# Loading expert tiles with transposing DMAs instead of transposing them on TensorE

## The chip, the cores and the metric

The kernel runs on one core of a Trainium2 chip. The metric is the device time in microseconds (us) of the whole program. The engines are PE (TensorE), DVE (VectorE), ACT (ScalarE), POOL (GpSimd) and SP (SyncE). SP computes nothing here. It issues DMAs, waits and reads registers.

## The reference

The input x has 16 x 256 = 4096 tokens of 128 features in float32. It is normalized, and the result is x plus a linear attention plus a mixture of experts, both of the normalized rows:

```
xn = layernorm(x)
out = x + attention(xn) + experts(xn)
# experts: 8 of them, each token goes to its best 2
logits = xn @ router_w.T ; probs = softmax(logits)
top_w, top_idx = top_k(probs, 2) ; top_w /= sum(top_w)
h = relu(xn @ w1[e].T + b1[e])          # 128 -> 512
y = h @ w2[e].T + b2[e]                 # 512 -> 128
experts(xn) = sum over the 2 chosen e of top_w * y
```

The attention has 16 heads of 8 features with an exponential feature map and no softmax over tokens. It plays no part in the change.

## The kernel before

**Stages.** First, rows of x are normalized and split into a high and a low float16 half (xs), turned on PE into xT, and routed. Each of the 2 x 4096 (token, expert) pairs gets a slot number. POOL scatters the rows of xs (256 values of float16 and 8 more, of which the first two hold the pair's number as an int32) into slot_dram, where the rows of an expert lie together. Meanwhile PE, ACT and DVE compute the attention. Then comes the expert loop over NT = 72 tiles of 128 slots. Its outputs y are scattered by POOL to y_dram, by pair number. At the end SP loads y_dram, ACT and DVE weigh and add the two parts, and SP stores the result.

**Loads.** SP's `load_tiles` (lines 329 to 335) is called 18 times, once for each round of four tiles. It reads four row numbers into registers (`reg_load`). For each tile u of the round it waits until the load of tile u of the round before has landed (not in the first round), then issues one DMA of 128 rows x 264 float16 from slot_dram into xg[:, t, :]. xg holds all 72 tiles, so SP never waits for a buffer. Line 342 then waits for all scatters of y, and line 348 loads them.

**The expert loop.** Per tile t:

- DVE copies the weight set of the tile's expert (`fetch_set`, line 739), three tiles ahead.
- ACT writes the bias b1 into a PSUM bank (`seed`, line 458), two tiles ahead.
- PE transposes the two halves of the tile in xg into PSUM (`slots`, lines 961 to 968), two tiles ahead. ACT copies them to xgT in SBUF (`rows`, line 450). xgT has two buffers.
- PE runs 12 matmuls of layer 1 (`layer1`) one tile ahead: 4 chunks by high x high, high x low, low x high.
- ACT takes relu in float16 (`hidden`, line 464) and DVE the low part (`low`, line 743).
- PE runs 1 matmul for the bias b2 and 12 of layer 2 (`layer2`). The last four need DVE's low part.
- ACT evicts y (`output`, line 470) into one of four buffers yb, once the scatter of tile t - 4 has landed. POOL scatters it (line 294), with the pair numbers in xg as the index.

PE's matmuls all carry line 783 in the profile, which is that of the helper `mm`. The order on every engine is fixed by the program: on PE slots(t + 2), layer1(t + 1), layer2(t); on ACT seed(t + 2), rows(t + 2), hidden(t + 1), output(t); on DVE fetch_set(t + 3), low(t + 1). A loop over rounds has four tiles written out, so each engine passes a loop turn once in four tiles. There DVE also reads the next registers.

Of the kernel before, what the change touches and what calls it, by code (L numbers as in the profile page):

```python
# [21 lines left out]
F16 = mybir.dt.float16  # L22
BF16 = mybir.dt.bfloat16
I32 = mybir.dt.int32
# [3 lines left out]
ACT = mybir.ActivationFunctionType  # L28
AX = mybir.AxisListType
ds = bass.ds  # L30

P = 128
C = 128
HEADS, HD = 16, 8
E, F = 8, 512
FC = F // P
# [5 lines left out]
def build(nc, x, wq, wk, wqT, wkT, wvT, woT, bq, bk, bv, bo, R, rwT, w1T, b1, w2T, b2, out):  # L42
# [19 lines left out]
    with ExitStack() as ctx:  # L62
        def sb(name, shape, dt=F32):
            return ctx.enter_context(nc.sbuf_tensor(name, shape, dt))
# [7 lines left out]
        xin = sb("xin", [P, NJ, C])  # L72
        xs = sb("xs", [P, NJ, RW], F16)
        xT = sb("xT", [P, 2, T], F16)
        xg = sb("xg", [P, NT, RW], F16)

        WSET = 4 * F + C + 2 * FC
        wset_ints = sb("wsets", [P, E * WSET], I16)
# [5 lines left out]
        wraw = sb("wraw", [P, E * F])  # L84
        wraw2 = sb("wraw2", [P, E * F])

        early = xg[:, :, :].rearrange("p t c -> p (t c)")
        b1_raw = early[:, 0:2 * E * FC].bitcast(F32).rearrange("p (e f) -> p e f", e=E)
        b2_raw = early[:, 2048:4096].bitcast(F32).rearrange("p (e f) -> p e f", e=E)
        b2_hi = early[:, 5120:6144].rearrange("p (e f) -> p e f", e=E)  # L90
# [82 lines left out]
        hidden_bank = [bank[i] for i in (2, 3, 6, 7)]  # L173

        free2 = xT[:, :, :].rearrange("p s n -> p (s n)")
        xgT = free2[:, 0:4 * P].rearrange("p (b s n) -> p b s n", b=2, s=2)
        hh = free2[:, 1024:1024 + 2 * F].rearrange("p (b f) -> p b f", b=2)
        hl = free2[:, 2048:2048 + 2 * F].rearrange("p (b f) -> p b f", b=2)
        yb = free2[:, 3072:3072 + 8 * C].bitcast(F32).rearrange("p (b c) -> p b c", b=4)
# [28 lines left out]
        def _(po):  # L208
# [78 lines left out]
            for t in range(NT):  # L287
                if t >= 4:

                    po.wait_ge(scatter_in[t % 4], t // 4 * 16)  # L290
                    po.sem_inc(S["y_free"], 1)

                po.wait_ge(S["y_out"], t + 1)
                po.indirect_dma_start(out=y_dram, out_offset=bass.IndirectOffsetOnAxis(ap=xg[:, t, 2 * C:2 * C + 2].bitcast(I32), axis=0),  # L294
                                      in_=yb[:, t % 4, :], in_offset=None).then_inc(scatter_in[t % 4], 16)


        @block.sync
        def _(sp):
            for i in range(4):  # L300
                sp.dma_start(xin[:, i * XQ:(i + 1) * XQ, :],
                             x_rows[i * XQ * P:(i + 1) * XQ * P].rearrange("(j p) c -> p j c", p=P)).then_inc(x_in[i], 16)

            for dst, src in ((bqk[:, 0:1], bq), (bqk[:, 1:2], bk), (bv_bc[:, :], bv.partition_broadcast(P)),
                             (bo_bc[:, :], bo.partition_broadcast(P)), (b1_raw, b1),
                             (b2_raw[0:1, :, :], b2), (b2_raw[32:33, :, :], b2)):
                sp.dma_start(dst, src).then_inc(S["biases_in"], 16)
            sp.dma_start(wraw[:, :], w1T).then_inc(S["w1_in"], 16)
            sp.dma_start(wraw2[:, :], w2T).then_inc(S["w2_in"], 16)

            sp.wait_ge(S["consts"], at["pads"])
            sp.dma_start(slot_dram[E * REGION:].rearrange("(u p) c -> p u c", p=P), pads[:, E:, :]).then_inc(S["padded"], 16)

            sp.wait_ge(S["pads_known"], 1)
            pad_regs = [ctx.enter_context(sp.register(f"pad{i}")) for i in range(4)]
            for half in range(2):
                sp.reg_load(pad_regs, pad_row[0:1, half * 4:half * 4 + 4])
                for i in range(4):
                    row = sp.snap(pad_regs[i], min_val=0, max_val=E * REGION - P)
                    sp.dma_start(slot_dram[ds(row, P)], pads[:, half * 4 + i, :]).then_inc(S["padded"], 16)  # L320

            sp.wait_ge(S["experts_known"], 1)
            sp.wait_ge(S["biases_split"], 1)
            sp.wait_ge(S["padded"], 16 * (E + 1))
            for u in range(4):
                sp.wait_ge(place_in[u], 16 * (2 * NJ // 4))
            row_regs = [ctx.enter_context(sp.register(f"row{i}")) for i in range(4)]

            def load_tiles(r, first=False):
                sp.reg_load(row_regs, row_i[0:1, ds(r * 4 + 1, 4)])  # L330
                for u in range(4):
                    row = sp.snap(row_regs[u], min_val=0, max_val=E * REGION + (E - 1) * P)
                    if not first:
                        sp.wait_ge(rows_in[u], r * 16)
                    sp.dma_start(xg[:, ds(r * 4 + u, 1), :].rearrange("p a c -> p (a c)"), slot_dram[ds(row, P)]).then_inc(rows_in[u], 16)

            load_tiles(0, first=True)
            with sp.Fori(1, NT // 4) as r:
                load_tiles(r)

            for i in range(4):
                sp.wait_ge(scatter_in[i], 16 * (NT // 4))

            sp.wait_ge(S["w_lo"], 2 * NG)
            for g in range(NG):
                for k, dst in ((0, wraw), (1, wraw2)):
                    rows = y_dram[k * T + g * GN:k * T + (g + 1) * GN]
                    sp.dma_start(dst[:, g * GN:(g + 1) * GN].rearrange("p (j c) -> p j c", c=C),  # L348
                                 rows.rearrange("(j p) c -> p j c", p=P)).then_inc(y_in[g], 16)
            for g in range(NG):  # L350
                sp.wait_ge(S["summed"], g + 1)
                sp.dma_start(out_rows[g * GN:(g + 1) * GN].rearrange("(j p) c -> p j c", p=P),
                             xin[:, g * GT:(g + 1) * GT, :]).then_inc(S["stored"], 16)
            sp.wait_ge(S["stored"], 16 * NG)
# [3 lines left out]
        def _(ac):  # L358
# [86 lines left out]
            ac.activation(ex2[:, :], d2[:, :], ACT.Exp, scale=1.0 / RS).then_inc(S["exp_out"], 1)  # L445


            def rows(t, b):
                ac.wait_ge(S["slots_tr"], t + 1)
                ac.activation(xgT[:, b, :, :].rearrange("p s c -> p (s c)"), bank[b][:, 0:P].bitcast(F16),  # L450
                              ACT.Copy).then_inc(S["slots_ready"], 1)

            def seed(t, u, first=False):

                ac.wait_ge(S["set_ready"], t + 1)
# [15 lines left out]

            attended(NG - 1)
            seed(0, 0, first=True)
            rows(0, 0)
            rows(1, 1)
            seed(1, 1, first=True)
            hidden(0, 0)
            for t in range(4):
                seed(t + 2, (t + 2) % 4, first=(t < 2))
                rows(t + 2, t % 2)  # L480
                hidden(t + 1, (t + 1) % 4)
                output(t, t, wait_free=False)
            with ac.Fori(1, NT // 4 - 1) as r:
                for u in range(4):
                    seed(r * 4 + u + 2, (u + 2) % 4)
                    rows(r * 4 + u + 2, u % 2)
                    hidden(r * 4 + u + 1, (u + 1) % 4)
                    output(r * 4 + u, u)
            for t in range(NT - 4, NT):
                if t + 2 < NT:  # L490
                    seed(t + 2, (t + 2) % 4)
                    rows(t + 2, t % 2)
                if t + 1 < NT:
                    hidden(t + 1, (t + 1) % 4)
                output(t, t % 4)
# [10 lines left out]
        def _(ve):  # L506
# [246 lines left out]
            e = load_experts(0)  # L753
            fetch_set(0, 0, e[1], wait_used=False)

            ve.wait_ge(rows_in[0], 16)
            fetch_set(1, 1, e[2], wait_used=False)
            fetch_set(2, 2, e[3], wait_used=False)
            low(0, 0)
# [21 lines left out]
        def _(pe):  # L781
            def mm(o, l, r, start=False, stop=False):
                return pe.matmul(o, l, r, start=start, stop=stop, skip_group_check=True)  # L783
# [174 lines left out]
            pe_group(NG - 1, last=True)  # L958


            def slots(t, u):

                b = u % 2
                pe.wait_ge(rows_in[u], (t - u) * 4 + 16)
                o = bank[b][:, 0:P].bitcast(F16)
                for s in range(2):
                    m = pe.transpose(o[:, s * P:(s + 1) * P], xg[:, ds(t, 1), s * C:(s + 1) * C].rearrange("p a c -> p (a c)"), id16[:, :])  # L967
                m.then_inc(S["slots_tr"], 1)

            def layer1(t, u):  # L970
                pe.wait_ge(S["slots_ready"], t + 1)
                pe.wait_ge(S["seeded"], t + 1)
                for c in range(FC):
                    o = hidden_bank[u][:, c * P:(c + 1) * P]
                    h, l = (wset[u][:, s * F + c * P:s * F + (c + 1) * P] for s in range(2))
                    mm(o, h, xgT[:, u % 2, 0, :])
                    mm(o, h, xgT[:, u % 2, 1, :])
                    m = mm(o, l, xgT[:, u % 2, 0, :], stop=(c == FC - 1))
                m.then_inc(S["h_ready"], 1)

            def layer2(t, u, first=False):
# [15 lines left out]
            def four_tiles(r, first=False, last=False):  # L997
                for u in range(4):
                    t = r * 4 + u
                    if not (last and u >= 2):  # L1000
                        slots(t + 2, (u + 2) % 4)
                    if not (last and u == 3):
                        layer1(t + 1, (u + 1) % 4)
                    layer2(t, u, first=(first and u < 2))
# [12 lines left out]

            pe.wait_ge(S["acc_ready"], NG)
            set_banks(hidden_bank[2:])
            slots(0, 0)  # L1020
            slots(1, 1)
            layer1(0, 0)
            four_tiles(0, first=True)
            with pe.Fori(1, NT // 4 - 1) as r:
# [31 lines left out]
```

## Time and profile before

| | |
|---|---|
| time before, median of 3 runs | 291.41 us (291.25 to 291.55) |
| time of the profiled execution | 290.56 us |
| its span, first to last instruction | 288.8 us |
| instructions | 8222 |
| mean granted TensorE clock | 0.937 |
| PE busy | 206.2 us, 2757 matmuls and transposes |
| DVE / ACT / POOL busy | 201.4 / 184.0 / 147.6 us |

Times in the profile count from the start of the span. PE's matmuls are pipelined, so one instruction's duration (about 220 ns) is longer than the distance between two starts. PEld is PE's weight load, which runs beside the matmul before. ACT's instructions overlap in the same way, so one goes by the distances of starts. DMA share is the mean busy share of the 16 DMA engines. SPq is SP's queue: its rows are issues of DMAs, and their duration is the time the issue holds the queue, not that of the transfer.

### The profile page before, as it was taken

Reading aid. Unit: us, or ns where it says so; the run is one execution under the profiler, and the core shown is the slowest. Engines: PE = TensorE matmul, PEld = TensorE weight load, DVE = VectorE, ACT = ScalarE, POOL = GpSimd, SP = SyncE. Lnnn points to the kernel's source line nnn. Section 1 sums busy time; section 2 is a strip of 40 time slices with the busy share of each in tenths; the row PEclk is TensorE's granted clock in tenths of the full one; section 3 lists DMA queues with packets and bytes.
Section 4 is the critical chain, followed back from the end, with each engine's and each line's share of the span. In section 5 each row is a group of like instructions: output and inputs, shape, how many; then the busy total and the mean of one; then the engine's idle time right before and its main releaser. Section 6 shows DMA issues by size and latency. Waiting matters only on the chain.

```text
span 288.8 us, 8222 instructions
## 1 busy us (share of the span) xinstructions
PE 206.2 (71%) x2757; PEld 185.2 (64%) x2757; DVE 201.4 (70%) x567; ACT 184.0 (64%) x432; POOL 147.6 (51%) x176
## 2 busy tenths in 40 slices
PE   0152232287966999998669999999999999993000
PEld 0152132165855888886369999999999999992000
DVE  3686857602796665568668888888888888881594
ACT  1775761016532454454069999999999999992472
POOL 4154777777787775000007656565656566564000
PEclk9999999999997999999669999999999999999555
DMA  7994111141111111132223434421111111111999
GB/s 201 310 401 132 46 53 47 40 131 47 49 47 57 47 47 46 48 75 65 61 67 102 111 99 116 120 74 45 37 45 36 36 45 45 36 45 50 288 291 284
DMA packets 35924, 28.34 MB, mean 98 GB/s; under 512 B 4802, under 2 KB 33474, under 8 KB 35652
## 3 DMA queue, kind: packets, MB, share of 16 engines
q1 hardware_dynamic: 30404, 18.69, 23.9%
q0 software_dynamic: 4352, 9.05, 9.2%
q10 hardware_dynamic: 1152, 0.40, 0.6%
q8 instruction: 7, 0.11, 0.2%
q14 instruction: 9, 0.07, 0.1%
HBM read 15.91 MB, written 12.22 MB: 97 GB/s over the span
## 4 chain that ended last, share of the span: by engine, by line
PE 27%; POOL 21%; issue 18%; ACT 12%; DVE 12%; DMA 4%; SPq 3%; DVEq 1%; POOLq 0%; ACTq 0%
PE bank L783 23%; POOL y_dram L294 21%; ACT xn L377 4%; SPq L348 3%; PE bank L795 2%; DMA wraw<-y_dram 2%; ACT xs L380 2%; PE bank L923 2%; DMA xin<-in_x 2%; ACT bank L458 1%; ACT xT L464 1%; DVE st L523 1%; DVE att L666 1%; DMA y_dram<-xT,xg 1%; ACT xT L450 1%
## 5 line engine op out<-in xcount | busy, mean ns | idle before, releaser
L294 POOL DMA_INDIRECT y_dram<-xT,xg x72 | 70.4, 978 | 77.7 <-ACT xT L470 75.0
L255 POOL DMA_INDIRECT slot_dram<-xs,slot_i x64 | 64.5, 1008 | 26.8 <-issue 13.1
L743 DVE SCALAR_TENSOR_TENSOR xT<-bank,xT 128x512 f16<-128x512 f32 x72 | 49.5, 687 | 13.8 <-ACT xT L464 13.5
L783 PE MATMUL bank<-xT,xs 128*128 128x128 f16 x648 | 45.6, 221 | 0.0
L783 PE MATMUL bank<-xs,xT 128*128 128x128 f16 x648 | 45.1, 219 | 0.1
L739 DVE COPY xs<-wsets 128x2184 int16 x54 | 39.9, 740 | 6.5 <-issue 6.4
L464 ACT ACTIVATE xT<-bank 128x512 f16<-128x512 f32 x72 | 43.1, 598 | 1.3 <-PE bank L783 1.2
L783 PEld LDWEIGHTS bank<-xT,xs 128*128 128x128 f16 x648 | 38.6, 99 | 0.3
L783 PEld LDWEIGHTS bank<-xs,xT 128*128 128x128 f16 x648 | 38.4, 98 | 0.4 <-DVE xT L743 0.3
L783 PE MATMUL bank<-xT 128*128 128x128 f16 x432 | 30.8, 222 | 3.1 <-ACT xT L450 3.1
L458 ACT ACTIVATE bank<-xs 128x512 f32<-128x512 f32 x54 | 32.2, 596 | 0.3
L795 PE MATMUL bank<-id,xs 128*128 128x128 f16 x64 | 8.1, 306 | 33.6 <-ACT xs L380 18.1
L783 PEld LDWEIGHTS bank<-xT 128*128 128x128 f16 x432 | 26.3, 100 | 3.3 <-ACT xT L450 3.3
L795 PEld LDWEIGHTS bank<-id,xs 128*128 128x128 f16 x64 | 6.4, 140 | 33.9 <-ACT xs L380 18.4
L450 ACT ACTIVATE xT<-bank 128x256 f16<-128x256 f16 x72 | 26.8, 373 | 0.0
L415 ACT ACTIVATE xn<-bank,bqk 128x512 f32<-128x512 f32 x16 | 11.0, 688 | 18.8 <-PE bank L783 18.5
L470 ACT ACTIVATE xT<-bank 128x128 f32<-128x128 f32 x72 | 20.2, 280 | 4.4 <-PE bank L783 4.2
L967 PE MATMUL bank<-id,xg 128*128 128x128 f16 x144 | 21.3, 225 | 0.6
L419 ACT ACTIVATE xn<-bank,bpq 128x512 f32<-128x512 f32 x8 | 5.5, 688 | 22.9 <-PE bank L783 22.9
L783 PE MATMUL bank<-xT,WH 128*128 (+1 forms) x48 | 15.8, 413 | 2.4 <-ACT xn L415 2.4
L501 ACT ACTIVATE wraw<-wraw,gate 128x128 f32<-128x128 f32 x32 | 10.2, 390 | 10.8 <-DMA wraw<-y_dram 10.8
L629 DVE TENSOR_TENSOR att<-bank,bv_bc 128x512 f32<-128x512 f32 x8 | 5.5, 690 | 14.8 <-PE bank L783 14.7
(149 smaller groups left out, 414.2 us busy)
## 6 DMA issues: line engine op xcount, KB each, us to landing
xg<-slot_dram SPq DMA_DIRECT2D x72, 66.0 KB
wraw<-y_dram SPq DMA_DIRECT2D x16, 256.0 KB, 5.3
xin<-in_x SPq DMA_DIRECT2D x4, 512.0 KB, 7.3
wraw<-in_w1T SPq DMA_DIRECT2D x1, 2048.0 KB, 8.4
wraw<-in_w2T SPq DMA_DIRECT2D x1, 2048.0 KB, 13.7
out<-xin SPq DMA_DIRECT2D x8, 256.0 KB, 4.4
y_dram<-xT,xg POOLq DMA_INDIRECT x72, 2.2
slot_dram<-xs,slot_i POOLq DMA_INDIRECT x64, 2.3
```

What stands on the lines that cost most here:

```text
L255: po.indirect_dma_start(out=slot_dram, out_offset=bass.IndirectOffsetOnAxis(ap=slot_i[:, k, j:j + 1], axis=0), in_=xs[:, j, :], in_offset= ...
L294: po.indirect_dma_start(out=y_dram, out_offset=bass.IndirectOffsetOnAxis(ap=xg[:, t, 2 * C:2 * C + 2].bitcast(I32), axis=0), in_=yb[:, t % ...
L377: last = ac.activation(xn[:, b, i, :], xin[:, j, :], ACT.Identity, scale=rstd[:, j:j + 1], bias=shift[:, j:j + 1])
L450: ac.activation(xgT[:, b, :, :].rearrange("p s c -> p (s c)"), bank[b][:, 0:P].bitcast(F16), ACT.Copy).then_inc(S["slots_ready"], 1)
L458: ac.activation(hidden_bank[u][:, :].rearrange("p (f n) -> p f n", f=FC), wset[u][:, WSET - 2 * FC:].bitcast(F32).unsqueeze(2).to_broadcas ...
L464: ac.activation(hh[:, u % 2, :], hidden_bank[u][:, :], ACT.Relu).then_inc(S["hh_ready"], 1)
L470: ac.activation(yb[:, u, :], bank[4 + u % 2][:, 0:C], ACT.Copy, scale=1.0 / (WS * WS)).then_inc(S["y_out"], 1)
L739: ve.tensor_copy(wset[u].bitcast(I16), wset_ints[:, ds(e, WSET)]).then_inc(S["set_ready"], 1)
L743: ve.scalar_tensor_tensor(hl[:, u % 2, :], hidden_bank[u][:, :], 0.0, hh[:, u % 2, :], ALU.max, ALU.subtract).then_inc(S["hl_ready"], 1)
L783: return pe.matmul(o, l, r, start=start, stop=stop, skip_group_check=True)
L795: last = pe.transpose(o[:, to:to + P], xs[:, ds(g * GT + j, 1), s * C:(s + 1) * C].rearrange("p a c -> p (a c)"), id16[:, :])
L967: m = pe.transpose(o[:, s * P:(s + 1) * P], xg[:, ds(t, 1), s * C:(s + 1) * C].rearrange("p a c -> p (a c)"), id16[:, :])
```

## The change

The tile goes from slot_dram to SBUF already transposed: a transposing DMA puts the two 128 x 128 halves of the tile into xgT, which now holds all 72 tiles. The two float16 that hold the pair number don't pass through it. A second, small DMA per tile loads them into slot_ids, from where POOL's scatter takes its index. Both DMAs of a tile raise the same semaphore, so whoever needs the tile waits for both. `slots` on PE and `rows` on ACT go with all their calls, and `layer1` waits for the loads instead of ACT. The early biases and padding rows that lay in xg now lie in the same place of xgT.

```
@@ -72,7 +72,8 @@
-        xg = sb("xg", [P, NT, RW], F16)
+        xgT = sb("xgT", [P, NT, 2, P], F16)
+        slot_ids = sb("slot_ids", [P, NT, 2], F16)
...
-        xgT = free2[:, 0:4 * P].rearrange("p (b s n) -> p b s n", b=2, s=2)
...
-                po.indirect_dma_start(out=y_dram, out_offset=bass.IndirectOffsetOnAxis(ap=xg[:, t, 2 * C:2 * C + 2].bitcast(I32), axis=0),
+                po.indirect_dma_start(out=y_dram, out_offset=bass.IndirectOffsetOnAxis(ap=slot_ids[:, t, :].bitcast(I32), axis=0),
...
@@ -331,8 +331,10 @@
                     if not first:
-                        sp.wait_ge(rows_in[u], r * 16)
-                    sp.dma_start(xg[:, ds(r * 4 + u, 1), :].rearrange("p a c -> p (a c)"), slot_dram[ds(row, P)]).then_inc(rows_in[u], 16)
+                        sp.wait_ge(rows_in[u], r * 32)
+                    sp.dma_start_transpose(xgT[:, ds(r * 4 + u, 1), :, :].rearrange("p a s n -> p (a s) n"),
+                                           slot_dram[ds(row, P), 0:2 * C]).then_inc(rows_in[u], 16)
+                    sp.dma_start(slot_ids[:, ds(r * 4 + u, 1), :].rearrange("p a c -> p (a c)"), slot_dram[ds(row, P), 2 * C:2 * C + 2]).then_inc(rows_in[u], 16)
...
-            def rows(t, b):
-                ac.wait_ge(S["slots_tr"], t + 1)
-                ac.activation(xgT[:, b, :, :].rearrange("p s c -> p (s c)"), bank[b][:, 0:P].bitcast(F16),
-                              ACT.Copy).then_inc(S["slots_ready"], 1)
-
...
-            ve.wait_ge(rows_in[0], 16)
+            ve.wait_ge(rows_in[0], 32)
...
-            def slots(t, u):
-
-                b = u % 2
-                pe.wait_ge(rows_in[u], (t - u) * 4 + 16)
-                o = bank[b][:, 0:P].bitcast(F16)
-                for s in range(2):
-                    m = pe.transpose(o[:, s * P:(s + 1) * P], xg[:, ds(t, 1), s * C:(s + 1) * C].rearrange("p a c -> p (a c)"), id16[:, :])
-                m.then_inc(S["slots_tr"], 1)
-
             def layer1(t, u):
-                pe.wait_ge(S["slots_ready"], t + 1)
+                pe.wait_ge(rows_in[u], (t - u) * 8 + 32)
                 pe.wait_ge(S["seeded"], t + 1)
+                hi, lo = (xgT[:, ds(t, 1), s, :].rearrange("p a n -> p (a n)") for s in range(2))
                 for c in range(FC):
                     o = hidden_bank[u][:, c * P:(c + 1) * P]
                     h, l = (wset[u][:, s * F + c * P:s * F + (c + 1) * P] for s in range(2))
-                    mm(o, h, xgT[:, u % 2, 0, :])
-                    mm(o, h, xgT[:, u % 2, 1, :])
-                    m = mm(o, l, xgT[:, u % 2, 0, :], stop=(c == FC - 1))
+                    mm(o, h, hi)
+                    mm(o, h, lo)
+                    m = mm(o, l, hi, stop=(c == FC - 1))
                 m.then_inc(S["h_ready"], 1)
```

## Rows read from the trace of the kernel before

**Rows 1.** The page: engines over the whole span.

```profile
PE 206.2 (71%) x2757; PEld 185.2 (64%) x2757; DVE 201.4 (70%) x567; ACT 184.0 (64%) x432; POOL 147.6 (51%) x176
```

**Rows 2.** Windows: stretch, its length, busy us of each engine, clock, DMA share, GB/s.

```profile
core 0: us, PE busy (x) PEld busy (x) DVE busy (x) ACT busy (x) POOL busy (x), PEclk, DMA share, GB/s
140.00:155.00 15.00, 11.13 (x135) 10.03 (x134) 9.77 (x19) 8.05 (x20) 3.14 (x3) 0.67 0.33 76
155.00:265.00 110.00, 106.81 (x1822) 102.95 (x1819) 89.38 (x134) 103.01 (x269) 67.30 (x70) 1.00 0.22 65
265.00:289.00 24.00, 0.00 (x0) 0.00 (x0) 14.12 (x40) 10.22 (x32) 0.00 (x0) 0.52 0.98 263
```

**Rows 3.** Timeline of PE's weight loads, one tile: start us, us, what, how many.

```profile
201.18 0.15 PEld L967 LDWEIGHTS bank<-id,xg 128*128 x2
201.29 0.71 PEld L783 LDWEIGHTS bank<-xT,xs 128*128 128x128 f16 x12
201.96 0.10 PEld L783 LDWEIGHTS bank<-xs,ones 128*128 128x128 f16 x1
202.02 0.71 PEld L783 LDWEIGHTS bank<-xs,xT 128*128 128x128 f16 x12
202.69 0.15 PEld L967 LDWEIGHTS bank<-id,xg 128*128 x2
```

**Rows 4.** Timeline of ACT in the same tile.

```profile
201.69 0.59 ACT L458 ACTIVATE bank<-xs 128x512 f32<-128x512 f32 x1
202.21 0.37 ACT L450 ACTIVATE xT<-bank 128x256 f16<-128x256 f16 x1
202.47 0.59 ACT L464 ACTIVATE xT<-bank 128x512 f16<-128x512 f32 x1
203.02 0.28 ACT L470 ACTIVATE xT<-bank 128x128 f32<-128x128 f32 x1
```

**Rows 5.** Timeline of DVE after a loop turn; in brackets its idle time before.

```profile
200.84 0.80 DVE L739 COPY xs<-wsets 128x2184 int16 x1 [0.41 <-issue]
201.56 0.67 DVE L743 SCALAR_TENSOR_TENSOR xT<-bank,xT 128x512 f16<-128x512 f32 x1
202.16 0.71 DVE L739 COPY xT<-wsets 128x2184 int16 x1
```

**Rows 6.** The chain that ended last: two scatters, 32 tiles apart.

```profile
168.20 0.96 POOL y_dram L294
...
219.29 0.96 POOL y_dram L294
```

**Rows 7.** SP's tile loads: ns min/median/max of an issue, first and last start.

```profile
L335 SPq DMA_DIRECT2D xg<-slot_dram x72: 342/342/1330, 118.6 to 190.3; - x72
```

**Rows 8.** Waits of SP's queue: us in total, times, longest.

```profile
SPq L342 <- DMA y_dram<-xT,xg: 74.7, 1, 74.7
```

**Rows 9.** Timeline of PE: the first layer 1.

```profile
146.72 1.46 PE L783 MATMUL bank<-xT 128*128 128x128 f16 x12 [3.08 <-ACT xT L450]
```

**Rows 10.** Timelines of PE and SP at the loop's end.

```profile
259.83 0.83 PE L783 MATMUL bank<-xT,xs 128*128 128x128 f16 x12
...
265.62 5.41 SPq L348 DMA_DIRECT2D wraw<-y_dram  x8
```

**Rows 11.** Line 335 in narrow windows: one round's first and fourth issue, the next first.

```profile
L335 SPq DMA_DIRECT2D xg<-slot_dram x1: 342/342/342, 184.2 to 184.2; - x1
...
L335 SPq DMA_DIRECT2D xg<-slot_dram x1: 342/342/342, 186.2 to 186.2; - x1
...
L335 SPq DMA_DIRECT2D xg<-slot_dram x1: 342/342/342, 188.2 to 188.2; - x1
```

**Rows 12.** The page: scatters of y, busy and mean ns; KB each, us to landing.

```profile
L294 POOL DMA_INDIRECT y_dram<-xT,xg x72 | 70.4, 978 | 77.7 <-ACT xT L470 75.0
...
y_dram<-xT,xg POOLq DMA_INDIRECT x72, 2.2
```

**Rows 13.** Line 335 in the first round, which has no waits.

```profile
L335 SPq DMA_DIRECT2D xg<-slot_dram x4: 346/356/370, 118.6 to 120.2; - x4
```

**Rows 14.** SP's loads of y, issues.

```profile
L348 SPq DMA_DIRECT2D wraw<-y_dram x16: 388/755/1254, 265.6 to 277.3; - x16
```

More of the change, by code:

```diff
@@ L85, in build @@
         wraw2 = sb("wraw2", [P, E * F])
-        early = xg[:, :, :].rearrange("p t c -> p (t c)")
+        early = xgT[:, :, :, :].rearrange("p t s n -> p (t s n)")
         b1_raw = early[:, 0:2 * E * FC].bitcast(F32).rearrange("p (e f) -> p e f", e=E)
@@ L473, in _ @@
             seed(0, 0, first=True)
-            rows(0, 0)
-            rows(1, 1)
             seed(1, 1, first=True)
@@ L479, in _ @@
                 seed(t + 2, (t + 2) % 4, first=(t < 2))
-                rows(t + 2, t % 2)
                 hidden(t + 1, (t + 1) % 4)
@@ L485, in _ @@
                     seed(r * 4 + u + 2, (u + 2) % 4)
-                    rows(r * 4 + u + 2, u % 2)
                     hidden(r * 4 + u + 1, (u + 1) % 4)
@@ L491, in _ @@
                     seed(t + 2, (t + 2) % 4)
-                    rows(t + 2, t % 2)
                 if t + 1 < NT:
@@ L999, in four_tiles @@
                     t = r * 4 + u
-                    if not (last and u >= 2):
-                        slots(t + 2, (u + 2) % 4)
                     if not (last and u == 3):
@@ L1019, in _ @@
             set_banks(hidden_bank[2:])
-            slots(0, 0)
-            slots(1, 1)
             layer1(0, 0)
```

## The prediction

> **What bounds the kernel now.** I read the page first, then the stretches of time, then single tiles of the expert loop, and last SP's queue, which does no arithmetic and hardly appears on the page. The page [rows 1] shows four engines busy between 51% and 71% of the span. That says little, because the stages have different limits. The table by stretches [rows 2] is what to look at: from 155 to 265 us, the expert loop, PE is busy 106.8 of 110 us and ACT 103.0, while DVE has 89.4 and POOL 67.3. The last 24 us are data transfer at a DMA share of 0.98, and PE does nothing there. The change touches only the expert loop and the loads that feed it.
>
> Inside a tile PE is full. The two transposes of one tile begin at 201.18 us and those of the next at 202.69 [rows 3]: 1.51 us for 2 transposes, 12 matmuls of layer 1, 1 of the bias and 12 of layer 2, so 27 instructions at 0.0559 us, with no gap. ACT is nearly as full: seed, rows, hidden, output begin at 201.69, 202.21, 202.47 and 203.02 [rows 4], and the next seed must follow. DVE needs 0.72 us from a set's copy to the low part and 0.60 us back to the next copy when nothing holds it up, 1.32 us for a tile, and 0.41 us more once in four tiles [rows 5]. A round of four tiles, read from the scatters in the chain, takes (219.29 - 168.20) / 8 = 6.39 us [rows 6]. That is 4 x 1.51 and 0.35 at the loop's turn.
>
> The loads are not in sight in that balance, and the reader should see why. All 72 tiles have their own place in xg, so SP runs ahead: its first load is issued at 118.6 us and its last at 190.3 [rows 7]. Then SP waits 74.7 us for the scatters [rows 8]. PE begins layer 1 of tile 0 at 146.7 us [rows 9] and layer 1 of tile 71 at 259.8 [rows 10]. So the loads have 28 us of lead at the start and 69 us at the end. The load queue takes (71.7 - 2.0) / 17 = 4.10 us for a round of four, where the 2.0 us is the way from the first to the fourth issue of a round [rows 11]. Only 0.342 us of each step is the issue itself [rows 7].
>
> **The change, part by part.** *PE.* Per tile two of 27 instructions go: 0.112 us, 72 times, 8.0 us. The round falls to 6.39 - 0.45 = 5.94 us. *ACT.* The step from rows to hidden, 0.26 us of 1.51 [rows 4], goes, which leaves 1.25 us. ACT is no bound afterwards. It is priced at nothing, since PE's 1.40 us cover it. *DVE.* It keeps 4 x 1.32 + 0.41 = 5.69 us for a round, 0.25 us under PE's new round. It takes none of PE's gain, but only just: a DVE 5% slower would be even with PE. *POOL.* The scatter keeps its 0.98 us issue [rows 12]; its index comes from another tile and costs the same. A scatter lands 2.2 us after its issue, and the output buffer is wanted again four tiles later (5.9 us), so 2.7 us are spare. If the loads delay a scatter by less, nobody waits. All this is worth 8.0 us, if the tiles arrive in time.
>
> *SP.* This is where the change adds. Each tile has two DMAs instead of one. The second reads 4 bytes from each of 128 rows. Its price is that of one more issue with a register address and no wait ahead of it. The first round of loads has no waits: its four issues begin at 118.6 to 120.2 us, 0.53 us apart [rows 13]. The transposing load itself holds the queue for an unknown time T in place of 0.342 us. Then the round of the load queue is 4.10 + 4 x 0.53 + 4 x (T - 0.34) = 4.86 + 4T. The small load of tile 71 is issued 17 such rounds, three steps of 0.86 + T, one T and 0.2 us after 118.6, and lands 2.2 us later (taken from the scatters; the loads' own landing is not shown). The sum is 118.6 + 82.6 + 2.6 + 0.2 + 2.2 + 72T = 206.2 + 72T. Layer 1 of tile 71 now waits for both DMAs of the tile, so a late small load is as bad as a late tile.
>
> From the start of that layer 1 to the end of the span there are 288.8 - 259.8 = 29.0 us, and 1.8 us from the span to the time (290.56). Neither changes: after the last tile come its two layers, the scatter, SP's loads of y from 265.6 us [rows 10] and the stores.
>
> What T is, no row shows. Bounds from below: 0.342 us, if the queue does nothing more than for a plain copy. Bounds from above: SP's longest issue on this very line, 1.330 us [rows 7]; the longest load of y, 1.254 us [rows 14]; and POOL's issue of a scatter, 0.978 us in the mean [rows 12], which takes an address for each of 128 rows. A transposing load has to hand out rows in two halves to columns, more than a plain copy, so I put it near the dear rows and take their mean, (0.978 + 1.254 + 1.330) / 3 = 1.19 us. The round is then 9.6 us, or 2.40 a tile, against 1.49 at which PE could go. Tile t lands at about 122.2 + 2.40t and PE asks at 146.7 + 1.49t: the lead is used up at tile 27, near 187 us. From there the loop goes at the pace of SP. PE's saved 8.0 us, ACT's and POOL's spare time all turn into waiting. The last pair lands at 206.2 + 72 x 1.19 = 291.9 us.
>
> A PE that idles 0.9 us in every tile may also lose clock. From 140 to 155 us, the stretch with PE's pauses ahead of the loop, it was busy 11.1 of 15 us and the granted clock averaged 0.67, so part of it ran at the lower of the two levels, 1.2 GHz [rows 2]. While the loop waits for loads, this is covered. Uncovered are the last 38 matmuls, which at half clock would cost 2 us more at most; I take 1. Sum: 291.9 + 29.0 + 1.8 + 1 = 323.7; I say 323. The profiled run of before is 0.85 us under the median of its runs (291.41), which is less than my rounding of T.
>
> The page "VectorE: DVE Perf Modes" of the Trainium skill, section "The three transpose paths", gives a DMA transpose of 128x128 two-byte elements 1309 ns and TensorE's 390 ns, so it speaks against the change. No row here shows such a DMA. With 1.31 us as T for the whole tile the sum would be 332.3 instead of 323.7. With that figure for each of a tile's two blocks, T = 2.62, it would be 426.
>
> **The rivals.** *A: the transposing load stays hidden and the kernel gets faster.* This is the other side. For it speaks that a plain issue takes 0.342 us and SP has 28 us of lead. It decides at one point: 206.2 + 72T must stay under the 251.8 us at which the shorter loop wants tile 71, so T under 0.63 us. Then PE's 8.0 us are all gained: 282.5 us. Up to T = 0.74 the kernel is still not slower. Against it: T may be barely twice a plain issue's, since the second load has already eaten 2.1 us a round. "Advanced Engine Details and Errata" of the Trainium skill, section "X-Bar Transpose (TRN2)", says that transpose DMAs are as fast as regular ones. No row here shows one. With T = 0.342 its sum is rival A's 282.5.
>
> *B: each tile costs like two transposes.* If the load is worked off block by block, or if the DMA engines and not the queue's issue set the pace, T is at least twice the 0.978 us of the dearest regular issue, 1.96 us, and the time is 206.2 + 141.1 + 31.8 = 379 us. For it speaks that the tile has two halves of 128x128. Against it, the DMA share is only 0.22 in the loop [rows 2] and a tile is 64 KB.
>
> *C: nearly nothing changes,* because the late loads eat just what PE saves: T between 0.74 and 0.76 us. This is a narrow place between A and the forecast.
>
> **How the numbers follow.** Forecast, the load queue sets the end with T between 0.86 and 1.58 us: chance 0.80; 300 to 352 us, by 206.2 + 72T + 31.8. Rival A 0.13. Rival C 0.02. Between C and 300 us 0.01. Rival B and everything above 352 us 0.04. The range 300 to 352 is thus the forecast's own; it holds the three dear rows (308 to 334 us) with room for an issue a quarter longer. Slower by over 0.2%, about what can be told from no change here: 0.80 + 0.01 + 0.04 = 0.85. Within 0.2%: 0.02. Faster: 0.13.
>
> **What the profile after would show.** SP's issues at the tile load with a mean near 1.2 us, alternating with short ones; the last near 289 us instead of 190.3; SP's wait for the scatters gone from 74.7 us to some 5. The loop from tile 27 on at 2.4 us a tile, PE waiting for DMA before layer 1, and in the first tiles a round of 5.9 us at full clock, which shows that PE's saving is real. ACT at 1.25 us a tile in that first part. The prediction is wrong if the issue takes under 0.74 us, if several transposing loads overlap behind a short issue, or if their transfers last longer than the issue and pile up.

## The result: slower, 325.08 us against 291.33

The changed kernel takes 325.08 us in the median of four runs (324.47 to 325.23), the kernel before 291.33 us (291.22 to 291.55) beside it. The ratio is 1.1153, with a 95% interval of 1.112 to 1.1186. The forecast was 323 us with a range of 300 to 352.

The page of the kernel after. The engines' line answers to [rows 1]: PE and ACT have fewer instructions than before (PE is busy as long as before all the same), and all engines are idle for longer.

```profile
PE 207.4 (64%) x2613; PEld 180.6 (56%) x2613; DVE 202.4 (63%) x567; ACT 171.5 (53%) x360; POOL 166.5 (51%) x176
```

The table by stretches of the kernel after, with the columns of [rows 2].

```profile
core 0: us, PE busy (x) PEld busy (x) DVE busy (x) ACT busy (x) POOL busy (x), PEclk, DMA share, GB/s
170.00:180.00 10.00, 9.88 (x172) 9.45 (x169) 9.12 (x14) 9.04 (x22) 7.21 (x7) 1.00 0.33 77
180.00:190.00 10.00, 8.77 (x144) 7.97 (x141) 8.51 (x13) 8.18 (x20) 6.31 (x6) 1.00 0.29 67
190.00:200.00 10.00, 6.57 (x100) 5.75 (x100) 5.89 (x10) 6.06 (x14) 5.75 (x5) 1.00 0.26 56
230.00:260.00 30.00, 20.67 (x315) 18.45 (x315) 16.20 (x24) 16.70 (x37) 16.11 (x13) 0.99 0.26 57
```

The reader should compare the counts of PE's instructions. Until 180 us PE gets through 172 in 10 us. From 190 us it gets through 100, that is 4 tiles of 25, or 2.5 us a tile, and every other engine drops with it. No engine is full any more, and the DMA engines, at 0.26, are not either.

SP's queue in the kernel after shows why. This timeline covers one round: start, duration of the issue, what. It answers to [rows 11].

```profile
245.72 1.18 SPq L335 DMA_TRANSPOSE xgT<-slot_dram  x1
247.22 0.36 SPq L337 DMA_DIRECT2D slot_ids<-slot_dram  x1
247.83 1.20 SPq L335 DMA_TRANSPOSE xgT<-slot_dram  x1
249.25 0.39 SPq L337 DMA_DIRECT2D slot_ids<-slot_dram  x1
249.88 1.18 SPq L335 DMA_TRANSPOSE xgT<-slot_dram  x1
251.28 0.41 SPq L337 DMA_DIRECT2D slot_ids<-slot_dram  x1
251.92 1.17 SPq L335 DMA_TRANSPOSE xgT<-slot_dram  x1
253.31 0.41 SPq L337 DMA_DIRECT2D slot_ids<-slot_dram  x1
255.32 1.18 SPq L335 DMA_TRANSPOSE xgT<-slot_dram  x1
```

From 245.72 to 255.32 a round takes 9.60 us, against 4.0 before. A transposing load holds the queue for 1.18 us, a plain one held it for 0.34. The eight issues hold it for 6.3 of the 9.6 us. The other 3.3 us lie between them, where SP reads registers, works out addresses and turns its loop. The whole queue, one line each for the two loads, answering to [rows 7]:

```profile
L335 SPq DMA_TRANSPOSE xgT<-slot_dram x72: 1167/1182/2066, 118.6 to 290.4; - x72
...
L337 SPq DMA_DIRECT2D slot_ids<-slot_dram x72: 354/406/994, 120.1 to 291.8; - x72
```

The last tile load is issued at 290.4 us instead of 190.3. The waits of the kernel after from 150 us on: who waited, for whom, us in total, times, longest.

```profile
PEld bank L775 <- issue: 38.7, 43, 2.1
ACT xT L461 <- PE bank L775: 36.0, 42, 2.5
PE bank L775 <- DMA slot_ids<-slot_dram: 32.2, 41, 1.9
```

The end of the loop, PE's last layer 1 in the timeline of the kernel after, answering to [rows 10]:

```profile
293.47 0.84 PE L775 MATMUL bank<-xgT,xs 128*128 128x128 f16 x12 [0.42 <-DMA slot_ids<-slot_dram]
```

SP's one wait for the scatters, answering to [rows 8]:

```profile
SPq L344 <- DMA y_dram<-xT,slot_ids: 6.8, 1, 6.8
```

Layer 1 of tile 71 begins at 293.47 us, 1.7 us after the issue of that tile's small load at 291.8, and names it as what it waited for. SP's spare time at the loop's end has shrunk from 74.7 to 6.8 us, which is little more than the last tile's own way through the layers and the scatter.

### The profile page after: what moved, and what is told of

The parts are those of the page before. It is cut to its first block, busy times and chain, and to the rows that moved or that the text cites. A ratio compares the mean times of both kernels' runs of the same rounds, so it can differ in the third digit from the quotient of the medians.

```text
span 323.4 us, 7990 instructions
## 1 busy us (share of the span) xinstructions
PE 207.4 (64%) x2613; PEld 180.6 (56%) x2613; DVE 202.4 (63%) x567; ACT 171.5 (53%) x360; POOL 166.5 (51%) x176
## 3 DMA queue, kind: packets, MB, share of 16 engines
q1 hardware_dynamic: 51140, 18.59, 23.8%
## 4 chain that ended last, share of the span: by engine, by line
POOL 25%; PE 24%; issue 23%; DVE 12%; ACT 8%; DMA 4%; DVEq 1%; SPq 1%; POOLq 0%; ACTq 0%
POOL y_dram L294 25%; PE bank L775 21%; ACT xn L379 4%; DMA wraw<-y_dram 2%; PE bank L787 2%; ACT xs L382 2%; PE bank L915 1%; DMA xin<-in_x 1%; DVE xin L768 1%; DVE xin L764 1%; DVE st L515 1%; DVE att L658 1%; SPq L350 1%; DMA y_dram<-xT,slot_ids 1%; DVE zr L655 1%
## 5 line engine op out<-in xcount | busy, mean ns | idle before, releaser
L294 POOL DMA_INDIRECT y_dram<-xT,slot_ids x72 | 89.3, 1240 | 92.4 <-ACT xT L467 85.9
L775 PE MATMUL bank<-xgT,xs 128*128 (+1 forms) x648 | 49.3, 224 | 12.5 <-DMA slot_ids<-slot_dram 12.1
L775 PEld LDWEIGHTS bank<-xgT,xs 128*128 128x128 f16 x648 | 40.0, 100 | 19.5 <-issue 16.7
L775 PE MATMUL bank<-xs,xT 128*128 128x128 f16 x648 | 46.5, 223 | 0.1
L775 PEld LDWEIGHTS bank<-xs,xT 128*128 128x128 f16 x648 | 39.6, 100 | 0.4 <-DVE xT L735 0.3
L775 PE MATMUL bank<-xgT,xT 128*128 (+1 forms) x216 | 17.4, 232 | 23.4 <-DMA slot_ids<-slot_dram 20.1
L775 PEld LDWEIGHTS bank<-xgT,xT 128*128 128x128 f16 x216 | 14.0, 103 | 26.6 <-issue 26.1
L775 PE MATMUL bank<-xT 128*128 128x128 f16 x216 | 15.4, 222 | 0.0
L775 PE MATMUL bank<-WH,xT 128*128 128x128 f16 x128 | 15.3, 230 | 0.0
```

## The experiments

All were timed against the kernel before on the same chip. Its median was 292.0 us beside the first four, 291.03 beside the next three and 290.93 beside the last. Experiments 1, 2, 3 and 8 leave part of the work out, so their outputs are wrong: they measure a price and are no kernels to use.

**1. A plain copy in place of the transposing load.**

```
-                    sp.dma_start_transpose(xgT[:, ds(r * 4 + u, 1), :, :].rearrange("p a s n -> p (a s) n"),
-                                           slot_dram[ds(row, P), 0:2 * C])...
+                    sp.dma_start(xgT[:, ds(r * 4 + u, 1), :, :].rearrange("p a s n -> p (a s n)"),
+                                 slot_dram[ds(row, P), 0:2 * C])...
```

> The changed kernel with the transposing load replaced by a plain copy of the same 512 bytes a row into the same place. The tile is then not transposed; everything else, the small load of the pair numbers included, stays. If the hold of the queue by the transposing issue (1.18 us in the profile of the changed kernel) is the cause, SP's round falls from 9.60 to 4.10 + 4 x 0.535 = 6.2 us, its last issue comes near 230 us, nothing waits for it, and PE's and ACT's saving shows alone: 282.5 to 283.5 us. If the second load a tile or the traffic of small packets were the cause, it would stay above 291.

Measured: 283.60 us, ratio 0.9731 (0.969 to 0.9772). SP's loads, whole queue:

```profile
L335 SPq DMA_DIRECT2D xgT<-slot_dram x72: 342/343/1507, 118.5 to 228.7; - x72
```

The last load goes out at 228.7 us and PE's saving shows alone. PE's weight loads over one round, from layer 1 after one loop turn to layer 1 after the next:

```profile
201.59 0.74 PEld L775 LDWEIGHTS bank<-xgT,xs 128*128 128x128 f16 x12 [0.23 <-issue]
...
203.01 0.71 PEld L775 LDWEIGHTS bank<-xgT,xs 128*128 128x128 f16 x12
...
204.41 0.71 PEld L775 LDWEIGHTS bank<-xgT,xs 128*128 128x128 f16 x12
...
207.49 0.57 PEld L775 LDWEIGHTS bank<-xgT,xs 128*128 128x128 f16 x9 [0.25 <-issue]
```

Tile to tile it is 1.40 us, against 1.51 in [rows 3], and the round is 207.49 - 201.59 = 5.90 us. The medians of this run and of before are 8.4 us apart, and the interval of the ratio is 6.7 to 9.1 us: this agrees with the 8.0 that the two transposes a tile were priced at. So the second load, its 4-byte packets and the new layout cost nothing that can be told here.

**2. No small loads.** The scatters' indices are written once by POOL.

```
-                    sp.dma_start(slot_ids[:, ds(r * 4 + u, 1), :]..., slot_dram[ds(row, P), 2 * C:2 * C + 2]).then_inc(rows_in[u], 16)
+            made("ids", po.iota(slot_ids..., [[P, NT]], base=0, channel_multiplier=1))
```

> The changed kernel without the small loads: the scatters take constant pair numbers that POOL writes once, so y goes to other rows. SP's queue theory: the round is 4.10 + 4 x (1.18 - 0.34) = 7.46 us, the last tile lands near 253 us, about when the shortened loop wants it (252): 283 to 286 us. If not the issue but the transposing transfers set the pace (about 2.4 us a tile whatever is issued between them), it stays at 320 to 325.

Measured: 284.53 us (two runs), ratio 0.9764 (0.971 to 0.9817). SP's loads:

```profile
L336 SPq DMA_TRANSPOSE xgT<-slot_dram x72: 1167/1168/1884, 119.7 to 242.2; - x72
```

All 72 transposing loads are there and hold the queue as long as ever, 1.17 us each, and still the kernel is 40 us faster than the changed one. The transposing transfers keep up with 1.7 us a tile, (242.2 - 119.7) / 71, so they did not set the 2.4. What sets it is the sum of what SP does for the two loads of a tile. Experiments 1 and 2 take one of the two away each, and either is enough to hide the rest under the 28 us of lead.

**3. One half of each tile.** 128 x 128 in place of 128 x 256 per transposing load; layer 1 reads the high half twice.

```
-  sp.dma_start_transpose(xgT[:, ds(r * 4 + u, 1), :, :]..., slot_dram[ds(row, P), 0:2 * C])
+  sp.dma_start_transpose(xgT[:, ds(r * 4 + u, 1), 0, :]..., slot_dram[ds(row, P), 0:C])
```

> The changed kernel with only the high half of each tile (128 x 128) loaded by the transposing DMA; layer 1 reads it in place of the low half too. If the issue holds the queue by a fixed price for each DMA, its duration stays at 1.17 to 1.18 us and the time at 325 (323 to 326). If the hold grows with the blocks (0.59 us for each 128 x 128), the time falls by 72 x 0.42 = 30 us wherever the queue still sets it, to about 295.

Measured: 320.37 us, ratio 1.0994 (1.0945 to 1.1043).

```profile
L335 SPq DMA_TRANSPOSE xgT<-slot_dram x72: 1093/1102/1837, 119.8 to 286.1; - x72
```

Half the data shortens the hold from 1.18 to 1.10 us. 72 x 0.08 = 5.8 us, and 4.7 were gained. Both numbers lie between the two expectations, and near the fixed price; the time is below the 323 to 326 us that went with it.

**4. The kernel before with the small loads added.**

```
 sp.dma_start(xg[:, ds(r * 4 + u, 1), :]..., slot_dram[ds(row, P)]).then_inc(rows_in[u], 16)
+sp.dma_start(slot_ids[:, ds(r * 4 + u, 1), :]..., slot_dram[ds(row, P), 2 * C:2 * C + 2]).then_inc(rows_in[u], 16)
```

> The kernel before, with the small load of the pair numbers added behind each plain tile load, and the scatters taking them from the small tile. PE's transposes and ACT's copies stay. Queue theory: SP's round is 6.24 us against PE's 6.39, so the loads stay hidden by the lead of 28 us: 291.0 to 291.8, no change. If small 4-byte packets disturbed the scatters or PE, it would be slower by over 1 us. In the changed kernel POOL's scatter issue takes 1.24 us against 0.98; if the small tile of indices or the 4-byte packets cause that, it shows here as well, else it belongs to the transposing loads.

Measured: 291.13 us in ten runs, ratio 0.9992 (0.9969 to 1.0014). A second issue per tile is free as long as its queue has the room. POOL's scatter issue has a mean of 1034 ns here, between the 978 of before and the 1240 of after.

**5. Two tiles of four by transposing load.** The kernel before, but tiles 0 and 2 of each round come as in the changed kernel; PE's transposes and ACT's copies remain for tiles 1 and 3. Nothing of the computation is left out. The same test of TURNED stands in rows(t, u) on ACT and in slots(t, u) on PE.

```
+        TURNED, KEPT = [0, 2], [1, 3]
...
+                    if u in TURNED:
+                        sp.dma_start_transpose(xgD[:, ds(r * len(TURNED) + TURNED.index(u), 1), :, :]..., slot_dram[ds(row, P), 0:2 * C])
+                        sp.dma_start(slot_ids[:, ds(r * 4 + u, 1), :]..., slot_dram[ds(row, P), 2 * C:2 * C + 2])
+                        continue
                     sp.dma_start(xg[...], slot_dram[ds(row, P)])
...
+                if u in TURNED:
+                    return
```

> Tiles 0 and 2 of each round of four come by the transposing load with its small load, tiles 1 and 3 by the plain load with PE's transposes and ACT's copies as before. Queue theory: SP's round is 4.10 + 2 x 1.375 = 6.85 us, the last tile lands near 242 us and is wanted at 254, so all loads are hidden and half of PE's saving is gained: 286.5 to 288 us, faster than both kernels. If transposing loads cost something else beside the queue (PE or POOL slowed by their traffic), it would be at 290 or above.

Measured: 289.01 us (288.02 to 290.62, 12 runs) against 291.03, ratio 0.9933 (0.9914 to 0.9953). It is faster than both kernels. The loads are hidden as expected, the last one issued at 240.9 us:

```profile
L347 SPq DMA_TRANSPOSE tiles<-slot_dram x36: 1177/1188/1260, 118.4 to 238.8; - x36
...
L351 SPq DMA_DIRECT2D tiles<-slot_dram x36: 342/346/1055, 120.4 to 240.9; - x36
```

But only 2.0 of the 4.0 us came, and the time is above the expected 286.5 to 288. PE's weight loads over one round of this kernel. Layer 1 of tile 0 is the one that reads `tiles,xT`, since its weights lie in xT; the loop turns between the next layer 2 and the layer 1 behind it, at 204.72:

```profile
202.85 0.22 PEld L988 LDWEIGHTS bank<-id,tiles 128*128 x2
203.29 0.74 PEld L802 LDWEIGHTS bank<-tiles,xT 128*128 128x128 f16 x12 [0.22 <-issue]
...
204.05 0.71 PEld L802 LDWEIGHTS bank<-xs,xT 128*128 128x128 f16 x12
204.72 0.71 PEld L802 LDWEIGHTS bank<-xT,xs 128*128 128x128 f16 x12
...
206.11 0.15 PEld L988 LDWEIGHTS bank<-id,tiles 128*128 x2
206.29 0.77 PEld L802 LDWEIGHTS bank<-tiles,xs 128*128 128x128 f16 x12
...
209.55 0.35 PEld L802 LDWEIGHTS bank<-tiles,xT 128*128 128x128 f16 x5 [0.22 <-issue]
```

The round is 209.55 - 203.29 = 6.26 us, where 6.39 - 0.22 = 6.17 was expected: PE loses 0.09 us a round more, and over 18 rounds that is 1.6 us. The loss stands on issue and not on a wait for another engine. The pause of the round no longer stands at the turn, where no gap shows now. It stands ahead of layer 1 of the tiles that come transposed: from the transposes to that layer 1 it is 0.44 us (tile 0) and 0.18 us (tile 2), against 0.11 in [rows 3]. Together that is 0.40 us, where the turn of before cost 0.35. Why PE gets these instructions late was not tried, so the reason stays open.

**6. Three tiles of four.** As 5 with TURNED = [0, 1, 2].

> The same with tiles 0, 1 and 2 of each round transposed by DMA and tile 3 by PE. Queue theory: SP's round is 4.10 + 3 x 1.375 = 8.2 us, the last tile lands at 118.6 + 17 x 8.2 + 2.0 + 4.1 + 2.2 = 267 us; with 30.5 us from PE's transposes of the last tile to the end of the span and 1.8 on top, 299 us (297 to 301). If the loads were hidden, it would be 284.5.

Measured: 301.25 us, ratio 1.0352 (1.0307 to 1.0397). The time is just above the expected 297 to 301. The last tile load is issued at 266.4 us. So the edge lies between two and three of four, where the queue's model puts it.

**7. Eight row numbers at a time.** SP's loop turns nine times over eight tiles.

```
-                sp.reg_load(row_regs, row_i[0:1, ds(r * 4 + 1, 4)])
-                for u in range(4):
+                sp.reg_load(row_regs, row_i[0:1, ds(r * 8 + 1, 8)])
+                for v in range(8):
```

> The changed kernel with SP's loop over eight tiles a round, so eight row numbers are read into registers at once and the loop turns nine times instead of 18. Queue theory: one read and one turn cost 2.0 - 0.65 = 1.35 us more than a step, and nine of them go: 325.1 - 12 = 313 us (311 to 315). If the transposing transfers set the pace, nothing changes: 323 to 326.

Measured: 317.97 us, ratio 1.0926 (1.0879 to 1.0974). It is faster than 325.1, so it is the queue's time that counts, but by 7 us, not by 12. SP at two successive turns of this kernel:

```profile
210.32 0.41 SPq L338 DMA_DIRECT2D slot_ids<-slot_dram  x1
213.18 1.17 SPq L336 DMA_TRANSPOSE xgT<-slot_dram  x1
...
231.58 1.19 SPq L336 DMA_TRANSPOSE xgT<-slot_dram  x1
```

From the small load to the next transposing load it is 2.86 us with eight registers, and 255.32 - 253.31 = 2.01 with four, where a step without a turn takes about 0.64. So eight numbers cost one turn of 2.86 and one step of 0.64 in place of two turns of 2.0: 0.5 us less for eight tiles. The whole round of eight tiles is 231.58 - 213.18 = 18.40 us, 0.80 less than two rounds of 9.60, since the gaps inside the steps are a little shorter too. Nine times 0.80 is 7.2 us, and 7.1 were gained. The expectation took the cost of a read and a turn for fixed. It grows when eight numbers are read and eight tiles are written out; which of the two does it was not separated.

**8. One transposing load of 256 rows for two tiles,** from fixed rows of the slot memory.

```
-                    sp.dma_start_transpose(xgT[...], slot_dram[ds(row, P), 0:2 * C])
+                    if u % 2 == 0:
+                        sp.dma_start_transpose(xgT2[:, ds(r * 2 + u // 2, 1), :, :]..., slot_dram[ds(r * 16, 2 * P), 0:2 * C])
```

> The changed kernel with one transposing load of 256 rows for each pair of tiles in place of one of 128 rows for each tile; it reads fixed rows of the slot memory, so layer 1 gets other rows. The small loads stay one a tile. If an issue costs a fixed 1.02 us and 0.08 us for each 128 x 128 block (1.10 us for one block, 1.18 for two), it now takes 1.34 us for four; SP's round is 4.10 + 2 x (1.34 - 0.34 + 0.535) = 7.2 us and the time 283 to 286 us. If the price doubles with the rows (2.36 us), the round is 9.2 us and the time 315 to 320.

Measured: 283.66 us, ratio 0.9747 (0.9643 to 0.9851).

```profile
L337 SPq DMA_TRANSPOSE xgT<-slot_dram x36: 1197/1212/1283, 118.8 to 242.9; - x36
```

Twice the rows hold the queue for 1.21 us instead of 1.18. The time is where it was expected. The hold is not: the expectation took 0.08 us for each block and so 1.34 us for four. One, two and four blocks of 128 x 128 cost 1.10, 1.18 and 1.21 us: nearly all of the price is per issue.

## Why the prediction was right, and where it was off

**PE's and ACT's saving, 8.0 us: right.** It shows in experiment 1 with 8.4 us and a round of 5.90 us (5.94 forecast). In the changed kernel itself the early round shows it:

```profile
160.27 0.75 PEld L775 LDWEIGHTS bank<-xgT,xs 128*128 128x128 f16 x12 [0.29 <-issue]
...
166.19 0.74 PEld L775 LDWEIGHTS bank<-xgT,xs 128*128 128x128 f16 x12 [0.26 <-issue]
```

166.19 - 160.27 = 5.92 us, at a granted clock of 1.00 in this stretch. DVE did not take the gain. One sign of the forecast was not seen: ACT did not go at 1.25 us a tile there. Its `hidden` begins at 162.72 and again at 164.12 us:

```profile
162.72 0.59 ACT L461 ACTIVATE xT<-bank 128x512 f16<-128x512 f32 x1
...
164.12 0.59 ACT L461 ACTIVATE xT<-bank 128x512 f16<-128x512 f32 x1
```

That is 1.40 us, PE's own step. That ACT alone would need only 1.25 is not shown; it was no bound either way.

**The queue's round, 4.86 + 4T: right.** With the measured T of 1.18 it gives 9.58, and 9.60 was measured. The small load's 0.53 us fits too: experiment 1's last plain load at 228.7 us and its round of 4.10 + 4 x 0.535 = 6.24, 17 times from 118.5 us with three steps of 1.2 us, gives 228.2. Over the whole of the kernel after the queue was 2.1 us later than the model (last small issue at 291.8, forecast 291.9 - 2.2 = 289.7). Single issues are longer there than the median, up to 2.07 us.

**T = 1.19 us: right in size, by a choice among rows that had another cause.** The three dear rows were a POOL scatter and two plain SP issues lengthened by other things. None was a transposing load. That their mean came within 0.01 us of the measured 1.18 is luck; what the rows could carry was the range. Experiments 3 and 8 show what T really is, a nearly fixed hold of the queue. The forecast did not say whether T grew with the blocks. The page "VectorE: DVE Perf Modes" of the Trainium skill, section "The three transpose paths", gives 1309 ns for 128 x 128; the runs have 1.10 us for the hold of SP's queue by that size, and show no duration of the transfer to set beside it. With 1309 once a tile the sum was 332, with it twice 426; measured 325.

**The lead used up at tile 27, near 187 us: right.** PE does 172 instructions in the 10 us to 180, 144 in the next, 100 after 190.

**From the last tile to the end, 29.0 + 1.8 + 1: right in sum, wrong in part.** It took 323.4 - 293.5 = 29.9 us and 1.7. The landing of the small load was 0.5 us shorter than the 2.2 taken. The 1 us for a lower clock was wrong: layer 1 of the last tile takes 0.84 us for its 12 matmuls, as at 259.83 us of before [rows 10], and the granted clock was 0.99 of full, so 2.4 GHz, from 230 to 260 us although PE was busy for only 20.7 of 30. The 0.9 us came from the transfers behind the loop instead: from layer 1 of tile 71 to the first load of y it is 5.8 us in both kernels, and from there to the end of the span 24.1 us instead of 23.2.

**Rival A, hidden loads:** its condition was T under 0.63 us, and the measured hold is 0.55 us over that. It is what happens once an issue is cheap (experiment 1) or there is one fewer (experiments 2 and 8), and its 282.5 us was nearly met there, by 283.6 to 284.5. "Advanced Engine Details and Errata" of the Trainium skill, section "X-Bar Transpose (TRN2)", says transpose DMAs are as fast as regular ones. For the issue these traces disagree, 1.18 us against 0.34. For the transfer they agree, to within 3% of the packets' time. Both kernels below move the same 18.59 MB through the queue that holds SP's loads, the kernel after with transposing loads and experiment 1 with plain copies:

```profile
q1 hardware_dynamic: 51140, 18.59, 23.8%
...
q1 hardware_dynamic: 40772, 18.59, 26.6%
```

The packets take 23.8% of 323.4 us and 26.6% of 282.1 us, so 77.0 and 75.0 us of the 16 engines' time.

**Rival B, a price by the block or by the DMA engines:** refuted. Four blocks cost what two cost, and in experiment 2 the same transfers take at most 1.7 us a tile.

**Rival C, nearly nothing changes:** its T of 0.74 to 0.76 us is ruled out by the same 1.18.

## What to carry to other kernels

Before work is moved from an engine to a DMA, add up the issuing queue as if it were an engine: issues by their hold, the register reads, the turns. A queue that runs ahead has a lead and a slope, and a change of slope shows up only after the lead is gone, here after more than a third of the loop. A transposing load cost its queue 1.1 to 1.2 us from 32 to 128 KB, so it should carry several blocks (up to four were tried). If the layout doesn't allow that, give it only the share of tiles that the lead pays for.

## What was not expected

- The hold of a transposing issue barely depends on the data: 1.10, 1.18 and 1.21 us for 32, 64 and 128 KB.
- POOL's issue of a scatter got longer: 978 ns in the mean before, 1034 with plain and small loads (experiment 4), 1058 in experiment 1, 1062 with transposing loads alone (experiment 2), 1240 in the kernel after and 1237 in experiment 3. POOL had room, so no cost of it shows. It is longest where the loop waits for its loads, but SP's loads beside it are not the whole cause. The scatters that start after SP's last load have a mean of 0.96 us in the kernel after (only three), but 1.05 in experiments 1 and 2, 1.13 in experiment 4 and 1.01 in experiment 5. The cause stays open.
- Reading row numbers into registers and turning SP's loop costs about 1.4 us for four and 2.2 us for eight. Both are more than the hold of a transposing load.
